# Moving the batch-norm folding of a fused audio-tower kernel from a turn boundary into two turns

## The chip, the cores and the metric

One core of one Trainium2 chip (trn2). The metric is device time in microseconds (us) for one launch, median of several runs; lower is better.

## The reference

`x` is (64, 4, 256). Three stages follow one another, all in float32, with 64 features throughout.

```python
# 1. token stage, per batch row: 8 unrolled steps upwards and downwards
up   = relu(a + shift_r(up)   @ W2.T + b2)      # x8, a = x @ W1.T + b1
down = relu(a + shift_l(down) @ W2.T + b2)      # x8
h = relu(c + (shift_r(up) @ W4.T + b4) + (shift_l(down) @ W4.T + b4))
# 2. attention-like recurrence over layernorm(h), with exponential gates,
#    rms norm and a residual
h = h + attn(layernorm(h))
# 3. mixture of 8 experts on z = layernorm(h), two batch-normed layers each
def bn(h, g, b, m, v): return g * (h - m) * rsqrt(v + 1e-3) + b
h1 = relu(bn(z  @ W1[e] + b1[e], g1, be1, m1, v1))
h2 = relu(bn(h1 @ W2[e] + b2[e], g2, be2, m2, v2))
y  = h2 @ Wo[e] + bo[e]
h  = h + sum_e w[f, e] * y[e]                   # w = softmax(mean_b(z) @ Wr + br)
```

The folding of the title is algebra on the parameters alone: with s = g / sqrt(v + 1e-3) and t = (b - m) * s + be, a batch-normed layer is relu(z @ (W * s) + t). So W1 and W2 are multiplied once by s, and t becomes a bias. The kernel also folds the second layer's t into the output weights (`fwo_t`) and scales the router weights `wr` by 1/64.

## The kernel before

Everything is written out by hand for the five engines: each engine has its own list of instructions, which it runs in order, and semaphores between them. The 64 batch rows are cut into G = 8 groups. The main part is a software pipeline of turns `turn(0)` to `turn(9)` (lines 606 on ScalarE, 996 on TensorE, 1396 on VectorE, 467 on GpSimd). In turn `it` three groups are in work at once: group `it` passes the token stage (`mix`), group `it-1` the recurrence (`att`), and group `it-2` the norm and residual behind it (`late`). The token stage sets the skeleton: first the inputs (line 822), then layers 1 to 7. Before each layer the previous layer's four PSUM banks are evacuated by `relu(it, k)`: for k = 0 to 4 ScalarE takes banks 0 and 2 (line 551) and VectorE banks 1 and 3 (line 1307); for k = 5, 6 and 7 ScalarE takes all four. TensorE's layer k+1 waits for them (line 839). Between these layers lie, at hand-picked places, the steps of the other two groups. TensorE goes through the same list in the same order in each of the turns 2 to 7.

Steps of a turn that matter here, in VectorE's order: `relu(it,0)`, `relu(it,1)`; the normalised input `XC_IS` of the recurrence (line 1410), which waits for ScalarE's inverse deviation (line 643) and on which TensorE's projections wait (line 874); `relu(it,2)`; the scan (line 1420), which waits for ScalarE's logarithm (line 660); much else; the scaled values `V0` (line 1523); and at the end the last token result `HH` (line 1539), which waits for TensorE's last sums (line 953), and the products `HR` (line 1546), which wait for GpSimd's `EO` (line 490) and TensorE. On ScalarE: `relu(it,6)`, `relu(it,7)`, then `LF_UT` (line 734), and at the end its half of `HH` (line 744). The same engine's next turn starts right behind.

The folding stood between `turn(1, ...)` and `turn(2, ...)`: ScalarE computes 1/sqrt(v + eps) as exp(-0.5 ln(.)), once on small columns (lines 752, 754: `bn_s`) and once on rows broadcast over all partitions, 128x1024 (lines 756, 758: `v_rows`, which the profile shows as tile XN). VectorE then makes the columns (lines 1564 to 1577: `bn_s`, `bn_t`, `t2_pos`, `t2_neg`), multiplies the rows into the weights (lines 1580 and 1584: `fw1`, `fw2`), and makes `fwo_t` and `wr` (lines 1586, 1590). The first reader of any of this is TensorE's centring of `fw1` and `wr` between turns 2 and 3 (lines 1150 to 1156); the experts themselves start in turn 8. The rows arrive by four DMAs on SyncE's queue (line 373) and are waited for by count 64 of `rows_loaded`.

Of the kernel before, what the change touches and what calls it, by code (L numbers as in the profile page):

```python
# [7 lines left out]
ALU = mybir.AluOpType  # L8
ACT = mybir.ActivationFunctionType
AX_X = mybir.AxisListType.X  # L10

P = 128
D = 64
T = 256
NB = 64
# [10 lines left out]
EP = E // 2  # L26
# [8 lines left out]
TOK_EPS, RMS_EPS, BN_EPS = 1e-5, 1e-8, 1e-3  # L35
# [11 lines left out]
def build(nc, x, tok_in, tok_W2, tok_W4, Wq, bq, Wk, bk, Wv, bv,  # L47
          Wg, bg, input_bias, norm_scale, Wr, br, W1, b1, g1, be1, m1, v1, W2, b2, g2, be2, m2, v2, Wo, bo, out):
    with ExitStack() as ctx:
# [17 lines left out]
        fw1 = sb("fw1", [P, EP, P])  # L67
        fw2 = sb("fw2", [P, EP, P])
        fwo = sb("fwo", [P, EP, D])
        fwo_sw = sb("fwo_sw", [P, EP, D])  # L70
        fwo_t = sb("fwo_t", [P, EP, P])
        wr = sb("wr", [P, E])
# [6 lines left out]
        bn_s = sb("bn_s", [P, 2, EP])  # L79
        bn_t = sb("bn_t", [P, 2, EP])  # L80
        t2_pos = sb("t2_pos", [P, 2, EP])
        t2_neg = sb("t2_neg", [P, 2, EP])
# [69 lines left out]
        g_rows, v_rows = XN2[:, 6 * PC:7 * PC], XN2[:, 7 * PC:8 * PC]  # L152
# [28 lines left out]
        half = [slice(0, D), slice(D, P)]  # L181
# [36 lines left out]
        def bn_cols(name):  # L218
            i = NV + BN_ROWS.index(name) * EP
            return cols[:, i:i + EP]  # L220
# [10 lines left out]
        ffn_loaded = sem("ffn_loaded")  # L231
# [11 lines left out]
        setup_out = sem("setup_out")  # L243
        derived = sem("derived")
        bn_rs = sem("bn_rs")
        bn_ready = sem("bn_ready")
        rows_loaded = sem("rows_loaded")
        rows_rs = sem("rows_rs")
# [286 lines left out]
        def _(act):  # L535
# [11 lines left out]
            def relu(it, k):  # L547

                for j in range(4) if k in ON_ACT else (0, 2):
                    act.wait_ge(s["mix_mm"], 32 * it + 4 * k + j + 1)  # L550
                    nc.scalar.activation(U3[:, 2 * j:2 * j + 2, 1:T + 1], rowsof(TB[j][:, :]), ACT.Relu)\  # L551
                        .then_inc(s["relu_a"], 1)
# [24 lines left out]
            def att_plain(a, g):  # L577
# [25 lines left out]
                act.wait_ge(q["is"], g + 1)  # L603
                nc.scalar.activation(LI[:, :], LI[:, :], ACT.Exp).then_inc(q["eu"], 1)

            def turn(it, mix, att, late, plain=False):
                a, l = it - 1, it - 2
                gm, ga, gl = (it - G, a - G, l - G) if plain else (it, a, l)
# [106 lines left out]
                            .then_inc(s["e2_out"], 1)  # L715
                if mix:
                    relu(it, 6)
                if late:
                    for h in range(2):
                        act.wait_ge(s["var2_mm"], 2 * l + h + 1)  # L720
                        nc.scalar.activation(RSL[:, hs(h)], QB[2 + h][:, :], ACT.Ln, bias=TOK_EPS).then_inc(s["rs2_ln"], 1)
                    for h in range(2):
                        act.wait_ge(s["rs2_ln"], 2 * l + h + 1)
                        nc.scalar.activation(RSL[:, hs(h)], RSL[:, hs(h)], ACT.Exp, scale=-0.5)\
                            .then_inc(s["rs2_out"], 1)
# [2 lines left out]
                    ahead_h2(3)  # L728
                if mix:
                    relu(it, 7)  # L730
                if att and not plain:
                    for h in range(2):
                        act.wait_ge(s["ut_mm"], 2 * a + h + 1)
                        nc.scalar.activation(LF_UT[:, hs(h)], QB[h][:, :], ACT.Identity).then_inc(s["ut_out"], 1)
                    act.wait_ge(s["ut0_mm"], a + 1)
                    nc.scalar.activation(UT0[:, :], QB[2][:, :], ACT.Identity).then_inc(s["ut0_out"], 1)
# [10 lines left out]
            act.wait_ge(derived, 3)  # L747
            turn(1, True, True, False)

            act.wait_ge(setup_out, 8)  # L750
            for i, n in enumerate(("v1", "v2")):
                nc.scalar.activation(bn_s[:, i, :], bn_cols(n), ACT.Ln, bias=BN_EPS).then_inc(bn_rs, 1)
            act.wait_ge(bn_rs, 2)
            nc.scalar.activation(bn_s[:, :, :], bn_s[:, :, :], ACT.Exp, scale=-0.5).then_inc(bn_rs, 1)
            act.wait_ge(rows_loaded, 64)
            nc.scalar.activation(v_rows, v_rows, ACT.Ln, bias=BN_EPS).then_inc(rows_rs, 1)
            act.wait_ge(rows_rs, 1)
            nc.scalar.activation(v_rows, v_rows, ACT.Exp, scale=-0.5).then_inc(rows_rs, 1)
            turn(2, True, True, True)
            for it in range(3, G):  # L760
                turn(it, True, True, True)
# [494 lines left out]
        def _(dve):  # L1256
# [46 lines left out]
            def relu(it, k):  # L1303

                for j in () if k in ON_ACT else (1, 3):
                    dve.wait_ge(s["mix_mm"], 32 * it + 4 * k + j + 1)
                    nc.vector.tensor_scalar(U3[:, 2 * j:2 * j + 2, 1:T + 1], rowsof(TB[j][:, :]), 0.0, None, ALU.max)\  # L1307
                        .then_inc(s["relu_v"], 1)
# [81 lines left out]
            def range_check():  # L1390
# [2 lines left out]
                dve.wait_ge(range_all, 1)  # L1393
                nc.vector.tensor_scalar(wide_i[:, :], wide_f[0:1, 3:4], WIDEST, None, ALU.is_gt).then_inc(wide_ready, 1)

            def turn(it, mix, att, late, plain=False):
                a, l = it - 1, it - 2
                gm, ga, gl = (it - G, a - G, l - G) if plain else (it, a, l)
# [4 lines left out]
                if mix:  # L1403
                    after(dve, s["fin_mm"], 2 * it)
                    relu(it, 0)
                    relu(it, 1)
                if att:
                    for h in range(2):
                        dve.wait_ge(s["rs_out"], 2 * a + h + 1)
                        nc.vector.tensor_tensor(XC_IS[:, hs(h)], QB[h][:, :], RS_FS[:, hs(h)], ALU.mult)\  # L1410
                            .then_inc(s["xn_out"], 1)
                if mix:
                    relu(it, 2)
                if att and plain:
                    att_plain(ga)
                if att and not plain:
# [98 lines left out]
                if att and not plain:  # L1515
                    scores(a, range(6, 8))
                    for h in range(2):
                        dve.wait_ge(s["proj_mm"], 12 * a + 10 + h + 1)
                        nc.vector.scalar_tensor_tensor(out=V[:, hs(h)], in0=QB[2 + h][:, :], scalar=col("bv"), in1=SQ[:, hs(h)],
                                                       op0=ALU.add, op1=ALU.mult).then_inc(s["u_out"], 1)  # L1520
                    for n in range(SB):
                        dve.wait_ge(s["u_out"], 2 * a + n // 2 + 1)
                        nc.vector.tensor_scalar(V0[:, C * n:C * n + C], V[:, T * n:T * n + C], lam[:, n:n + 1],
                                                math.exp(-REF), ALU.mult, ALU.mult).then_inc(s["u0_out"], 1)
                if mix:
                    relu(it, 7)
                if late and gl < G - 1:
# [29 lines left out]
            nc.vector.tensor_scalar(out_scale, col("norm_scale"), RMS_SCALE ** 0.5, None, ALU.mult)\  # L1557
                .then_inc(derived, 1)
            turn(1, True, True, False)
            dve.wait_ge(setup_out, 8)  # L1560

            dve.wait_ge(bn_rs, 3)
            for i, (gn, bn, mn) in enumerate((("g1", "b1", "m1"), ("g2", "b2", "m2"))):
                nc.vector.tensor_tensor(bn_s[:, i, :], bn_s[:, i, :], bn_cols(gn), ALU.mult).then_inc(bn_ready, 1)
                nc.vector.tensor_tensor(bn_t[:, i, :], bn_cols(bn), bn_cols(mn), ALU.subtract).then_inc(bn_ready, 1)
            dve.wait_ge(bn_ready, 4)
            nc.vector.tensor_tensor(bn_t[:, :, :], bn_t[:, :, :], bn_s[:, :, :], ALU.mult).then_inc(bn_ready, 1)
            dve.wait_ge(bn_ready, 5)
            for i, ben in enumerate(("be1", "be2")):
                nc.vector.tensor_tensor(bn_t[:, i, :], bn_t[:, i, :], bn_cols(ben), ALU.add).then_inc(bn_ready, 1)  # L1570

            dve.wait_ge(bn_ready, 7)
            for e in range(2):
                for k in range(2):
                    nc.vector.tensor_copy(t2_pos[half[e ^ k], k, :], bn_t[half[e], 1, :]).then_inc(t2_ready, 1)
            dve.wait_ge(t2_ready, 4)
            nc.vector.tensor_scalar(t2_neg[:, :, :], t2_pos[:, :, :], -1.0, None, ALU.mult).then_inc(t2_ready, 1)
            dve.wait_ge(ffn_loaded, 16 * N_FFN)
            dve.wait_ge(rows_rs, 2)
            nc.vector.tensor_tensor(v_rows, v_rows, g_rows, ALU.mult).then_inc(rows_out, 1)  # L1580
            dve.wait_ge(rows_out, 1)
            for i, w in enumerate((fw1, fw2)):
                w = w[:, :, :].rearrange("q p c -> q (p c)")
                nc.vector.tensor_tensor(w, w, v_rows[:, 512 * i:512 * i + 512], ALU.mult).then_inc(folded, 1)
            for p in range(EP):
                mm = nc.vector.tensor_scalar(fwo_t[:, p, :].rearrange("q (t d) -> q t d", t=2),
                                             fwo[:, p, :].unsqueeze(1).to_broadcast([P, 2, D]),
                                             bn_t[:, 1, p:p + 1], None, ALU.mult)
            mm.then_inc(folded, 1)
            nc.vector.tensor_scalar(wr[:, :], wr[:, :], 1.0 / NB, None, ALU.mult).then_inc(bn_ready, 1)  # L1590
            turn(2, True, True, True)
            dve.wait_ge(fold_mm, 1)
            nc.vector.tensor_copy(wr[:, :], QB[0][:, 0:E]).then_inc(folded, 1)
# [105 lines left out]
```

## Time and profile before

| | us |
|---|---|
| median of 3 runs (567.32 to 568.85) | 568.5 |
| the profiled execution's own time | 568.22 |
| its span, first to last instruction | 566.5 |
| TensorE busy | 532.1 (94%) |
| VectorE busy | 401.1 (71%) |
| ScalarE busy | 378.4 (67%) |
| mean granted TensorE clock, share of full | 0.970 |

The profile's own time is the span and 1.7 us around it. TensorE is busy nearly throughout, so time lost on it is time lost on the whole; the other engines have room, but their order is fixed.

### The profile page before, as it was taken

The numbers are of one execution on the slowest core, as the hardware profiler recorded it, in microseconds if no ns is written. First come the engines' busy times: TensorE is split into PE (matmuls) and PEld (weight loads), VectorE is DVE, ScalarE is ACT, GpSimd is POOL, SyncE is SP. The second block draws the span as 40 slices with busy tenths as digits, with TensorE's granted clock in tenths as the row PEclk, the third lists the DMA queues.
The fourth block names the chain that finished last, engine by engine and source line by source line (L and its number), as shares of the span: only waits on it lengthen the run. The fifth ranks groups of instructions, "written<-read, shape, count | busy, mean of one in ns | idle before, by whom it ended". The sixth has DMA issues, their size and how long they took to land.

```text
span 566.5 us, 11816 instructions
## 1 busy us (share of the span) xinstructions
PE 532.1 (94%) x4698; PEld 240.7 (42%) x4698; DVE 401.1 (71%) x699; ACT 378.4 (67%) x671; POOL 142.6 (25%) x156
## 2 busy tenths in 40 slices
PE   6999979999999999999999998796999999999994
PEld 5534434454454454454454443243433333333331
DVE  6338867957967967967967946953278888666665
ACT  1668659859859859869869869866345455555551
POOL 9400200250160160160160250240031331313110
PEclk8999989999999999999999999988599999999998
DMA  3440000000000000000000000000001121121122
GB/s 69 88 97 2 1 22 1 2 22 2 1 22 1 2 22 2 1 23 2 1 1 2 1 2 1 0 2 7 1 1 30 28 38 27 31 39 20 20 38 39
DMA packets 41146, 10.05 MB, mean 18 GB/s; under 512 B 39669, under 2 KB 39837, under 8 KB 41085
## 3 DMA queue, kind: packets, MB, share of 16 engines
q1 hardware_dynamic: 39941, 8.32, 8.3%
q0 software_dynamic: 768, 0.69, 0.6%
q8 instruction: 40, 0.66, 0.5%
q10 hardware_dynamic: 376, 0.21, 0.1%
q14 instruction: 21, 0.17, 0.1%
HBM read 4.62 MB, written 4.59 MB: 16 GB/s over the span
## 4 chain that ended last, share of the span: by engine, by line
PE 72%; DVE 16%; ACT 5%; issue 5%; DMA 1%; ACTq 0%; DVEq 0%
PE TB L839 12%; PE TB L973 9%; PE QB L1207 9%; PE TB L981 5%; PE QB L981 4%; PE QB L874 4%; PE TB L953 3%; PE TB L821 3%; PE QB L894 3%; PE QB L901 3%; PE QB L918 3%; PE TB L901 2%; DVE U L1307 2%; ACT LF_UT L656 2%; DVE AT L1326 2%
## 5 line engine op out<-in xcount | busy, mean ns | idle before, releaser
L839 PE MATMUL TB<-U,w2T 64*64 64x512 f32 x896 | 146.8, 608 | 4.4 <-DVE U L1307 4.1
L551 ACT ACTIVATE U<-TB 128x512 f32<-128x512 f32 x176 | 96.8, 596 | 46.4 <-PE TB L821 46.0
L772 ACT ACTIVATE E<-TB,bn_t 128x512 f32<-128x512 f32 x112 | 70.9, 684 | 69.3 <-PE TB L973 69.3
L821 PE MATMUL TB<-X,w_in 42*64 42x512 bf16 x512 | 75.1, 389 | 4.2 <-DMA X<-x_parts_by_row 2.7
L973 PE MATMUL TB<-XN,fw 64*64 64x512 f32 x512 | 71.1, 610 | 3.6 <-issue 3.2
L839 PEld LDWEIGHTS TB<-U,w2T 64*64 64x64 f32 x896 | 49.3, 136 | 43.8 <-issue 17.9
L1307 DVE TENSOR_SCALAR U<-TB 128x512 f32<-128x512 f32 x80 | 52.4, 685 | 17.3 <-PE TB L821 17.3
L874 PE MATMUL QB<-XC_IS,wproj 64*64 64x512 f32 x384 | 61.6, 604 | 2.9 <-ACT LI L665 2.7
L1207 PE MATMUL QB<-E,fwo 64*64 64x512 f32 x224 | 58.0, 590 | 0.8 <-DVE E L1637 0.8
L1207 PE MATMUL QB<-E,fwo_sw 64*64 64x512 f32 x224 | 57.3, 590 | 0.0
L1637 DVE SCALAR_TENSOR_TENSOR E<-QB,t_neg,AT 128x512 f32<-128x512 f32 x54 | 38.1, 747 | 21.8 <-PE QB L981 21.8
L476 POOL TENSOR_TENSOR RSL<-HR,RSL 128x512 f32<-128x512 f32 x14 | 17.6, 1274 | 139.6 <-ACT RSL L683 139.6
L484 POOL TENSOR_TENSOR IK<-NN,M 128x512 f32<-128x512 f32 x16 | 20.1, 1274 | 122.9 <-DVE NN L1511 122.9
L1637 DVE SCALAR_TENSOR_TENSOR E<-TB,t_neg,AT 128x512 f32<-128x512 f32 x56 | 39.4, 746 | 15.0 <-PE TB L981 15.0
L531 POOL TENSOR_TENSOR XC_IS<-XC_IS,HR 128x512 f32<-128x512 f32 x15 | 19.1, 1274 | 102.3 <-DVE XC_IS L1645 102.3
L981 PE MATMUL TB<-E,fw 64*64 64x512 f32 x296 | 42.2, 617 | 0.3 <-ACT H L567 0.2
L821 PEld LDWEIGHTS TB<-X,w_in 42*64 42x64 bf16 x512 | 23.2, 107 | 36.4 <-issue 31.4
L973 PEld LDWEIGHTS TB<-XN,fw 64*64 64x64 f32 x512 | 20.0, 135 | 38.1 <-ACT E L772 23.0
L953 PE MATMUL TB<-U,w4T 64*64 64x512 f32 x128 | 33.7, 598 | 0.1
L1326 DVE TENSOR_TENSOR AT<-QB,causal 128x384 f32<-128x384 f32 x64 | 32.4, 547 | 1.9 <-PE QB L918 1.3
L874 PEld LDWEIGHTS QB<-XC_IS,wproj 64*64 64x64 f32 x384 | 18.8, 131 | 32.6 <-ACT LI L665 10.1
L1207 PEld LDWEIGHTS QB<-E,fwo 64*64 64x64 f32 x224 | 16.9, 133 | 32.2 <-issue 24.6
(252 smaller groups left out, 951.4 us busy)
## 6 DMA issues: line engine op xcount, KB each, us to landing
result<-V SPq DMA_DIRECT2D x64, 64.0 KB, 1.8
X<-x_parts_by_row SPq DMA_DIRECT2D x45, 48.0 KB
XN<-in_ffn_v SPq DMA_DIRECT2D x2, 256.0 KB, 4.6
XN<-in_ffn_g SPq DMA_DIRECT2D x2, 256.0 KB, 8.0
x_parts_by_row<-XN SPq DMA_DIRECT2D x3, 112.0 KB, 2.8
fw<-in_ffn_W POOLq DMA_DIRECT2D x2, 128.0 KB, 4.0
XN<-in_x SPq DMA_DIRECT2D x1, 224.0 KB, 2.8
X<-x_parts_by_row ACTq DMA_DIRECT2D x3, 48.0 KB
```

The source lines that it names most:

```text
L551: nc.scalar.activation(U3[:, 2 * j:2 * j + 2, 1:T + 1], rowsof(TB[j][:, :]), ACT.Relu)\
L772: nc.scalar.activation(H1[i % 2][:, k, :], TB[k][:, :], ACT.Relu, bias=bn_t[:, 0, p:p + 1]).then_inc(b["h1"], 1)
L821: mm = pe.matmul(TB[j][half[out_half], :], w_in[D * r:D * r + KA, 0, :], XB[D * r:D * r + KA, buf, 512 * j:512 * j + 512], start=(k == 0), ...
L839: pe.matmul(TB[j][half[r ^ (j in SWAPPED[k, late])], :], w2T[half[r], D * r:D * r + D], U3[half[r], 2 * j:2 * j + 2, 2 * down:2 * down + T ...
L874: mm = pe.matmul(bank[half[r ^ h], :], wproj[half[r], PROJ[p], :], XC_IS[half[r], hs(h)], start=True, stop=True)
L953: return pe.matmul(TB[j % 2][half[j // 2], :], w4T[half[r], :], U3[half[r], 2 * j:2 * j + 2, 2 * down:2 * down + T], start=False, stop=stop)
L973: mm = pe.matmul(banks[k][half[e], :], fw1[half[r], t % EP, D * e:D * e + D], XN2[half[r], HC * F:HC * F + HC], start=True, stop=True)
L981: mm = pe.matmul(banks[k][half[e ^ k], :], fw2[half[e], t % EP, D * e:D * e + D], hidden[half[e], k, :], start=True, stop=True)
L1207: mm = pe.matmul(QB[r][half[k], :], (fwo, fwo_sw)[k][half[r], p, :], src[half[r], k, :], start=(p == 0), stop=(p == EP - 1))
L1307: nc.vector.tensor_scalar(U3[:, 2 * j:2 * j + 2, 1:T + 1], rowsof(TB[j][:, :]), 0.0, None, ALU.max)\
L1326: nc.vector.tensor_tensor(AT[:, SB * (bb % 2) + bb // 2, :], QB[SCORE_BANK[bb]][:, 0:3 * C], causal[:, :], ALU.mult)\
L1637: nc.vector.scalar_tensor_tensor(out=rowsof(v[:, k, :]), in0=rowsof(bank[k] if bank else v[:, k, :]), scalar=t2_neg[:, k, t % EP:t % EP + ...
```

## The change

The same instructions with the same operands are issued from other places. On ScalarE, the columns' three activations and the rows' Ln move in front of `relu(1,7)`, and the rows' Exp behind it. On VectorE, the columns move to the end of turn 1, in front of the wait for `HH`; the rows' product and the two weight products go between `relu(2,1)` and `XC_IS` of turn 2; `fwo_t` and `wr` go behind `relu(2,2)`. No semaphore, buffer, DMA or TensorE instruction changes.

```diff
@@ ScalarE
+            def deviations():
+                act.wait_ge(setup_out, 8)
+                for i, n in enumerate(("v1", "v2")):
+                    nc.scalar.activation(bn_s[:, i, :], bn_cols(n), ACT.Ln, bias=BN_EPS).then_inc(bn_rs, 1)
+                act.wait_ge(bn_rs, 2)
+                nc.scalar.activation(bn_s[:, :, :], bn_s[:, :, :], ACT.Exp, scale=-0.5).then_inc(bn_rs, 1)
+                act.wait_ge(rows_loaded, 64)
+                nc.scalar.activation(v_rows, v_rows, ACT.Ln, bias=BN_EPS).then_inc(rows_rs, 1)
+            def row_deviations():
+                act.wait_ge(rows_rs, 1)
+                nc.scalar.activation(v_rows, v_rows, ACT.Exp, scale=-0.5).then_inc(rows_rs, 1)
...
                 if mix:
                     relu(it, 6)
+                if it == 1:
+                    deviations()
...
                 if mix:
                     relu(it, 7)
+                if it == 1:
+                    row_deviations()
...
             turn(1, True, True, False)
-            (the same eight lines of waits and activations)
             turn(2, True, True, True)
@@ VectorE
+            def fold_columns():
+                dve.wait_ge(setup_out, 8)
+                dve.wait_ge(bn_rs, 3)
...
+            def fold_rows():
+                dve.wait_ge(ffn_loaded, 16 * N_FFN)
+                dve.wait_ge(rows_rs, 2)
+                nc.vector.tensor_tensor(v_rows, v_rows, g_rows, ALU.mult).then_inc(rows_out, 1)
+                dve.wait_ge(rows_out, 1)
+                for i, w in enumerate((fw1, fw2)):
+                    w = w[:, :, :].rearrange("q p c -> q (p c)")
+                    nc.vector.tensor_tensor(w, w, v_rows[:, 512 * i:512 * i + 512], ALU.mult).then_inc(folded, 1)
+            def fold_out():
+                for p in range(EP):
+                    mm = nc.vector.tensor_scalar(fwo_t[:, p, :]..., bn_t[:, 1, p:p + 1], None, ALU.mult)
+                mm.then_inc(folded, 1)
+                nc.vector.tensor_scalar(wr[:, :], wr[:, :], 1.0 / NB, None, ALU.mult).then_inc(bn_ready, 1)
...
                     relu(it, 0)
                     relu(it, 1)
+                if it == 2:
+                    fold_rows()
                 if att:
                     for h in range(2):
                         dve.wait_ge(s["rs_out"], 2 * a + h + 1)
                         (XC_IS, line 1410)
                 if mix:
                     relu(it, 2)
+                if it == 2:
+                    fold_out()
...
                         (V0, line 1523)
+                if it == 1:
+                    fold_columns()
                 if mix:
                     relu(it, 7)
...
             turn(1, True, True, False)
-            (the same lines, 1560 to 1590)
             turn(2, True, True, True)
```

## Rows read from the trace of the kernel before

**Rows 1.** Waits of TensorE over the span: total us, times, longest us
```profile
PE TB L839 <- DVE U L1307: 4.1, 1, 4.1
```

**Rows 2.** Timeline, TensorE at turn 2's start: start, duration, instruction, idle before
```profile
74.27 0.63 PE L821 MATMUL TB<-X,w_in 42*64 42x512 bf16 x8
...
80.88 0.65 PE L839 MATMUL TB<-U,w2T 64*64 64x512 f32 x2 [4.11 <-DVE U L1307]
```

**Rows 3.** Timeline, ScalarE and VectorE between turns 1 and 2
```profile
72.58 0.30 ACT L752 ACTIVATE bn_s<-cols 128x4 f32<-128x4 f32 x2
...
74.10 1.06 ACT L758 ACTIVATE XN<-XN 128x1024 f32<-128x1024 f32 x1
...
75.07 0.15 DVE L1564 TENSOR_TENSOR bn_s<-bn_s,cols 128x4 f32<-128x4 f32 x1
...
76.81 1.22 DVE L1580 TENSOR_TENSOR XN<-XN 128x1024 f32<-128x1024 f32 x1
...
79.28 0.87 DVE L1586 TENSOR_SCALAR fwo_t<-fwo,bn_t 128x128 f32<-128x128 f32 x4
...
80.14 1.28 DVE L1307 TENSOR_SCALAR U<-TB 128x512 f32<-128x512 f32 x2
```

**Rows 4.** Timeline, VectorE's `XC_IS` of turn 2, and ScalarE's `HH` ending turn 2
```profile
86.98 1.29 DVE L1410 TENSOR_TENSOR XC_IS<-QB,RS_FS 128x512 f32<-128x512 f32 x2 [1.36 <-ACT RS_FS L643]
...
120.33 0.59 ACT L744 ACTIVATE HH<-TB 128x512 f32<-128x512 f32 x1
```

**Rows 5.** Timeline of turn 4, from its first matmul to its `HH`
```profile
166.79 0.63 PE L821 MATMUL TB<-X,w_in 42*64 42x512 bf16 x8
...
167.59 1.28 DVE L1307 TENSOR_SCALAR U<-TB 128x512 f32<-128x512 f32 x2
...
170.74 0.69 DVE L1307 TENSOR_SCALAR U<-TB 128x512 f32<-128x512 f32 x1 [0.39 <-PE TB L821]
...
173.34 1.29 DVE L1410 TENSOR_TENSOR XC_IS<-QB,RS_FS 128x512 f32<-128x512 f32 x2 [1.92 <-ACT RS_FS L643]
...
174.14 2.05 PE L874 MATMUL QB<-XC_IS,wproj 64*64 64x512 f32 x14
...
177.34 2.34 DVE L1420 TENSOR_TENSOR_SCAN NC_<-reset,LF_UT 128x512 f32<-128x512 f32 x2 [1.51 <-ACT LF_UT L660]
...
206.71 0.59 ACT L744 ACTIVATE HH<-TB 128x512 f32<-128x512 f32 x1
```

**Rows 6.** Busy time in stretches (us; PE, PEld, DVE, ACT, POOL; granted clock; DMA)
```profile
83.00:85.00 2.00, 2.00 (x16) 0.87 (x12) 0.56 (x2) 0.48 (x1) 0.00 (x0) 0.54 0.00 0
124.00:125.00 1.00, 0.29 (x8) 0.19 (x10) 0.66 (x2) 0.00 (x0) 0.00 (x0) 1.00 0.00 0
391.50:407.50 16.00, 15.03 (x74) 8.37 (x78) 3.27 (x9) 5.02 (x8) 0.00 (x0) 0.52 0.01 3
```

**Rows 7.** Timeline, turn 1's end: ScalarE's `relu(1,7)` and `LF_UT`, VectorE's `HH` and `HR`
```profile
64.58 2.16 ACT L551 ACTIVATE U<-TB 128x512 f32<-128x512 f32 x4 [1.86 <-PE TB L821]
...
68.86 1.09 ACT L734 ACTIVATE LF_UT<-QB 128x512 f32<-128x512 f32 x2 [2.12 <-PE QB L1099]
...
71.67 0.69 DVE L1539 TENSOR_SCALAR HH<-TB 128x512 f32<-128x512 f32 x1 [2.76 <-PE TB L953]
73.15 0.69 DVE L1546 TENSOR_TENSOR HR<-QB,EO 128x512 f32<-128x512 f32 x1 [0.79 <-PE QB L936]
74.46 0.69 DVE L1546 TENSOR_TENSOR HR<-QB,EO 128x512 f32<-128x512 f32 x1 [0.62 <-PE QB L936]
```

**Rows 8.** Timeline, GpSimd's `EO` in turns 1 and 2
```profile
69.08 2.50 POOL L490 TENSOR_TENSOR EO<-EO,RS_FS 128x512 f32<-128x512 f32 x2 [0.84 <-DVE V_UT L1523]
...
116.11 3.40 POOL L490 TENSOR_TENSOR EO<-EO,RS_FS 128x512 f32<-128x512 f32 x2 [0.84 <-DVE V_UT L1523]
```

**Rows 9.** Tile XN from 28 to 80 us: issue and landing times of the rows' DMAs
```profile
L373 SPq DMA_DIRECT2D XN<-in_ffn_g x2: 432/432/432, 31.0 to 31.5; - x2
...
DMA to landing us min/median/max: 3.7/6.5/8.7
```

More of the change, by code:

```diff
@@ L748, in _ @@
             turn(1, True, True, False)
[L750 to L758, printed above, removed]
             turn(2, True, True, True)
@@ L1394, in range_check @@
                 nc.vector.tensor_scalar(wide_i[:, :], wide_f[0:1, 3:4], WIDEST, None, ALU.is_gt).then_inc(wide_ready, 1)
+            def fold_columns():
+                dve.wait_ge(setup_out, 8)
+                dve.wait_ge(bn_rs, 3)
+                for i, (gn, bn, mn) in enumerate((("g1", "b1", "m1"), ("g2", "b2", "m2"))):
+                    nc.vector.tensor_tensor(bn_s[:, i, :], bn_s[:, i, :], bn_cols(gn), ALU.mult).then_inc(bn_ready, 1)
+                    nc.vector.tensor_tensor(bn_t[:, i, :], bn_cols(bn), bn_cols(mn), ALU.subtract).then_inc(bn_ready, 1)
+                dve.wait_ge(bn_ready, 4)
+                nc.vector.tensor_tensor(bn_t[:, :, :], bn_t[:, :, :], bn_s[:, :, :], ALU.mult).then_inc(bn_ready, 1)
+                dve.wait_ge(bn_ready, 5)
+                for i, ben in enumerate(("be1", "be2")):
+                    nc.vector.tensor_tensor(bn_t[:, i, :], bn_t[:, i, :], bn_cols(ben), ALU.add).then_inc(bn_ready, 1)
+                dve.wait_ge(bn_ready, 7)
+                for e in range(2):
+                    for k in range(2):
+                        nc.vector.tensor_copy(t2_pos[half[e ^ k], k, :], bn_t[half[e], 1, :]).then_inc(t2_ready, 1)
+                dve.wait_ge(t2_ready, 4)
+                nc.vector.tensor_scalar(t2_neg[:, :, :], t2_pos[:, :, :], -1.0, None, ALU.mult).then_inc(t2_ready, 1)
@@ new lines, in fold_rows @@
+            def fold_rows():
[8 more added lines that the diff above has]
+                for p in range(EP):
+                    mm = nc.vector.tensor_scalar(fwo_t[:, p, :].rearrange("q (t d) -> q t d", t=2),
+                                                 fwo[:, p, :].unsqueeze(1).to_broadcast([P, 2, D]),
+                                                 bn_t[:, 1, p:p + 1], None, ALU.mult)
+                mm.then_inc(folded, 1)
+                nc.vector.tensor_scalar(wr[:, :], wr[:, :], 1.0 / NB, None, ALU.mult).then_inc(bn_ready, 1)
@@ L1559, in _ @@
             turn(1, True, True, False)
[L1560 to L1590, printed above, removed]
             turn(2, True, True, True)
```

## The prediction

> **What bounds the kernel now.** I read the waits of TensorE first, since it is busy 94% of the span. Its one long wait in the steady part is 4.1 us, a single time, for a VectorE evacuation into U [rows 1]. The timeline at the start of turn 2 places it: TensorE begins the turn at 74.27, works off what it has, and stands still for 4.11 us until 80.88 [rows 2]. VectorE shows why: from 75.07 to 80.14 it does nothing but the folding, and only then `relu(2,0)` [rows 3]. ScalarE's part of the folding before it runs from 72.58 to the end of the Exp at 75.16 [rows 3].
>
> A turn without that block gives the price. Turn 4 runs the same list: first matmul at 166.79, VectorE's `relu` at 167.59, `XC_IS` at 173.34, `HH` at 206.71 [rows 5]. So in steady state `relu` comes 0.80 us after the turn's first matmul, `XC_IS` 6.55 us after it, and `HH` 33.37 us after `XC_IS`. In turn 2, `relu` comes 80.14 - 74.27 = 5.87 us after the first matmul, `XC_IS` 86.98 - 74.27 = 12.71 us, and `HH` 120.33 - 86.98 = 33.35 us after `XC_IS` [rows 2 to 4]. The whole excess of turn 2 is therefore **12.71 - 6.55 = 6.16 us**, and all of it arises ahead of `XC_IS`. 5.87 - 0.80 = 5.07 us of it is VectorE's late start. The other 1.09 us goes with the granted clock: behind the standstill it is 0.54 from 83 to 85 us, which is nearly all of that time at 1.2 instead of 2.4 GHz [rows 6].
>
> **The change, part by part.**
>
> *Removed: the block between the turns.* If it vanished altogether, turn 2 would become a turn like turn 4: -6.16 us. This counts the lost clock in: without the standstill I take it to stay up, as it did at 1.00 at turn 3's start, where TensorE was busy 0.29 of one microsecond [rows 6].
>
> *ScalarE in turn 1, columns and the rows' Ln.* These four activations ran from 72.58 to the start of the Exp at 74.10, so 1.52 us with their waits [rows 3]. In front of `relu(1,7)` ScalarE idles 1.86 us for TensorE [rows 7]. They fit with 0.3 us to spare: 0. If they missed, `relu(1,7)`, on which TensorE's final sums wait, would be late by the miss; the bound is 0 to 0.4 us. The Trainium skill's page "ScalarE: Activation LUTs", section Rules for kernel authors, budgets about 0.3 us per activation and 0.83 ns per element; three small ones and one of 1024 elements would be an estimated 2.05 us, 0.2 over the gap, and the gain that much smaller. The rows decide here, since they hold these very instructions.
>
> *ScalarE in turn 1, the rows' Exp.* 1.06 us [rows 3] into the 2.12 us that ScalarE idles ahead of `LF_UT` [rows 7]: 0, with 1 us to spare. The waits moved along are met long before: the rows' DMAs are issued by 31.5 and land after at most 8.7 us [rows 9], some 22 us before they are needed at about 63.
>
> *VectorE in turn 1, the columns.* Twelve small instructions, 76.81 - 75.07 = 1.74 us [rows 3]. Ahead of `HH` VectorE idles 2.76 us [rows 7]: 0, with 1 us to spare. Behind the waiting instruction are queued `HH` and `HR`. The columns now run beside GpSimd's `EO` (69.08, 2.50 us), which took 3.40 us in turn 2 [rows 8]. If VectorE's work beside it stretches it by as much as VectorE is busy, it ends at 71.58 + 1.74 = 73.3; the `HR` that needs its second half starts at 74.46, and the one for the first half, then done by 72.1, at 73.15 [rows 7]. Still 0; the cover for the stretch is about 1 us.
>
> *VectorE in turn 2, the rows into the weights.* Three instructions, from 76.81 to the start of the next at 79.28: 2.47 us [rows 3]. They stand between `relu(2,1)` and `XC_IS`. Turn 4's last `relu` there starts at 170.74 and two of them back to back take 1.28 against 0.69 for one, a pitch of 0.59 to 0.61, so VectorE is free at about 171.35. Add 2.47 and `XC_IS` can start at 173.82 instead of 173.34 [rows 5]. **That is 0.48 us late**: the gap is 1.92 and the work does not fit. What is late next is TensorE's projection, which in turn 4 starts at 174.14, 0.1 us behind the end of `XC_IS`'s first half [rows 5]; TensorE has nothing else in its order there, so it idles about half a microsecond. `relu(2,2)` is queued behind, and moves with it. Since everything from `XC_IS` to `HH` took the same 33.35 us in turn 2, where `XC_IS` was 6.16 us late, as in turn 4, nothing behind it makes a delay good. I charge all of it: +0.48. Lower bound 0 (something absorbs it), upper bound 2.47 - 1.36 = 1.1 us, if turn 2 keeps the shorter gap that it has now [rows 4].
>
> *VectorE in turn 2, `fwo_t` and `wr`.* Five instructions, 80.14 - 79.28 = 0.86 us [rows 3], into the 1.51 us ahead of the scan [rows 5]. The scan waits for ScalarE's logarithm, which hangs on the projection and moves by the same 0.48, so the gap stays: 0.
>
> *Queues and readers.* No DMA moves and none is passed. The first reader, TensorE's centring between turns 2 and 3, comes some 40 us later. The function table for Ln and Exp is not changed between the new places, and nothing is reloaded.
>
> **The sum**: -6.16 + 0.48 = -5.68 us. The profiled execution took 568.22 us, 0.3 less than the median 568.5. Against its own time this gives 562.5; against the median, **562.8 us**.
>
> **The rivals.**
>
> *A. All of it hides* (the block costs nothing in its new places). For it: `XC_IS` comes in two halves and TensorE has buffered work in other turns. Against it: the projection starts right behind `XC_IS` now. Time: 568.5 - 6.16 = 562.3 us.
>
> *B. A wait comes back bigger.* `fold_rows` meets the 1.36 us gap, or ScalarE misses its 1.86 us gap, or both: 1.1 + 0.4 us in place of 0.48. For it: the margin on ScalarE is only 0.3 us, and turn 2's gap was never seen without the block. Time: 568.5 - 6.16 + 1.5 = 563.8 us; with TensorE's clock falling once more as it did behind the standstill, another 1.1 us, 564.9.
>
> *C. Slower: the granted clock.* The new idle time ahead of the projection, in mid-turn, lets TensorE fall to 1.2 GHz, and there it stays long, as it does from 391.5 to 407.5 us at a mean of 0.52 [rows 6]. In a stretch where TensorE is the bound, a low stretch like that one loses 16 x 0.48 = 7.7 us; with the 0.48 us of delay that makes 8.2 and the time 568.5 - 6.16 + 8.2 = 570.5 us. It turns the result once the low stretch lasts over 2 x (6.16 - 0.48) = 11.4 us. Against it: 4.11 us of standstill was followed by a low stretch of only some three microseconds, and a larger gap than 0.5 us, at turn 3's start, by none [rows 6]. The Trainium skill's page "TensorE: Matmul & The Clock Gate", part 1 (the HAM clock gate), says that throttled is the default and activity releases it, and that the length of the low stretch varies from run to run with where the monitor stands. By that rule the fall behind the standstill agrees with this trace.
>
> **How the numbers follow.** The forecast with its delay of 0.25 to 0.7 us: 0.60. A: 0.17. B, or a remainder of some other kind that leaves a gain of over 1.7 us: 0.17. C at its full price 0.02; between the two, a gain eaten down to less than 1.7 us, 0.03; a larger gain than A's, 0.01. The runs of before spread from 567.32 to 568.85, so 0.3% (1.7 us) is about what a measurement can tell from no change. Low end: A's 562.3 less the 1.2 us by which the best run lies under the median, 561.1. High end: B's upper value, 564.9 or so. Faster 0.95, same 0.03, slower 0.02.
>
> **What the profile of the changed kernel would show.** TensorE's wait for U of 4.1 us is gone, and the clock is 1.00 from 76 to 87 us. ScalarE's `relu(1,7)` still starts at about 64.6 and `HH` of turn 1 at 71.7 and 72.1, so turn 2's first matmul is at 74.3. VectorE's `relu(2,0)` starts at about 75.1, the rows' product at about 78.8, `XC_IS` at about 81.3, waiting for no one, and TensorE shows a wait of some 0.5 us for it. Turn 2's `HH` on ScalarE is at 114.7. The scan follows an idle time of about 0.6 us, not none. A first matmul of turn 2 later than 74.3 would put the fault in turn 1; `XC_IS` at 80.8 would mean A; `HH` of turn 2 more than 33.4 us behind `XC_IS` would mean that the delay grows, or the clock of C.

## The result and the profile after

The changed kernel takes 562.17 us (median of 4, 560.58 to 562.52) against 568.36 us (median of 4, 567.32 to 568.85); the ratio is 0.9893, 95% interval 0.9865 to 0.9921, so 6.2 us less. Ratios and intervals here are worked out from the single runs, so they are not quite the quotients of the medians. Line numbers up to L606 are those of before; ScalarE's later lines are moved by 15 to 19, TensorE's by 10, VectorE's by 10 to 56.

The profiled execution took 560.58 us, the fastest of the four, so 7.6 us less than that of before. How much of it belongs to the change is read from ScalarE's `HH`, the last step of each turn. Timeline of the kernel after (start, duration, instruction), ScalarE's `HH` of turns 0, 1, 2, 3 and 7:

```profile
33.06 0.60 ACT L763 ACTIVATE HH<-TB 128x512 f32<-128x512 f32 x1 [2.67 <-PE TB L963]
71.62 0.59 ACT L763 ACTIVATE HH<-TB 128x512 f32<-128x512 f32 x1
114.16 0.59 ACT L763 ACTIVATE HH<-TB 128x512 f32<-128x512 f32 x1
158.45 0.59 ACT L763 ACTIVATE HH<-TB 128x512 f32<-128x512 f32 x1
...
326.79 0.59 ACT L763 ACTIVATE HH<-TB 128x512 f32<-128x512 f32 x1
```

From `HH` to `HH`, turn 2 takes 42.54 us. Before, it took 120.33 - 72.10 = 48.23 (the 72.10 is `HH` of turn 1 in the same timeline of before). That is **5.69 us less**, and it is the whole effect of the change: turn 1 takes 38.56 us in both, turn 3 takes 44.29 in both. The rest of the 7.6 us is not the change's: 0.48 us was already there at turn 0's end (33.06 against 33.54), and 1.53 us arose behind turn 7, where both kernels run the same instructions.

TensorE's waits in the kernel after (total us, times, longest us), where [rows 1] had 4.1 us for U:

```profile
PE QB L904 <- DVE HH L1531: 6.1, 8, 2.3
...
PE QB L884 <- DVE XC_IS L1462: 0.4, 2, 0.2
```

The timeline of the kernel after around turn 2's start, with what answers to [rows 2 to 5]:

```profile
73.80 0.63 PE L831 MATMUL TB<-X,w_in 42*64 42x512 bf16 x8
...
74.59 1.28 DVE L1317 TENSOR_SCALAR U<-TB 128x512 f32<-128x512 f32 x2
...
77.74 0.69 DVE L1317 TENSOR_SCALAR U<-TB 128x512 f32<-128x512 f32 x1 [0.39 <-PE TB L831]
...
78.35 1.22 DVE L1431 TENSOR_TENSOR XN<-XN 128x1024 f32<-128x1024 f32 x1
...
79.59 1.29 DVE L1435 TENSOR_TENSOR fw<-fw,XN 128x512 f32<-128x512 f32 x2
...
80.81 1.28 DVE L1462 TENSOR_TENSOR XC_IS<-QB,RS_FS 128x512 f32<-128x512 f32 x2
...
81.54 2.10 PE L884 MATMUL QB<-XC_IS,wproj 64*64 64x512 f32 x14 [0.24 <-DVE XC_IS L1462]
...
84.80 2.34 DVE L1474 TENSOR_TENSOR_SCAN NC_<-reset,LF_UT 128x512 f32<-128x512 f32 x2 [0.65 <-ACT LF_UT L675]
```

`relu(2,0)` comes 0.79 us after the first matmul, as in turn 4. `XC_IS` comes 7.01 us after it, where turn 4 has 6.55: no idle time stands before it in the row, so VectorE came to it straight from the weights. From `XC_IS` to `HH` it is 33.35 us, again as before.

At turn 1's end one thing looks different from what was foreseen. VectorE's columns and GpSimd's `EO` in the kernel after:

```profile
68.58 0.15 DVE L1413 TENSOR_TENSOR bn_t<-cols 128x4 f32<-128x4 f32 x1
68.61 2.50 POOL L490 TENSOR_TENSOR EO<-EO,RS_FS 128x512 f32<-128x512 f32 x2 [0.84 <-DVE V_UT L1577]
68.76 1.14 DVE L1415 TENSOR_TENSOR bn_t<-bn_t,bn_s 128x8 f32<-128x8 f32 x1
...
69.94 1.27 DVE L1418 TENSOR_TENSOR bn_t<-bn_t,cols 128x4 f32<-128x4 f32 x2
...
72.02 0.17 DVE L1425 TENSOR_SCALAR t_neg<-t_pos 128x8 f32<-128x8 f32 x1
72.10 0.68 DVE L1595 TENSOR_SCALAR HH<-TB 128x512 f32<-128x512 f32 x1
```

An instruction that took 0.17 us in the old place takes 1.14 us, and the twelve reach from 68.36 to 72.19. VectorE's `HH` at 72.10 comes behind ScalarE's (71.62); in [rows 7], at 71.67, it came ahead of it (72.10). Still the next turn's first matmul comes 2.18 us behind ScalarE's `HH`, against 2.17 before (73.80 - 71.62, 74.27 - 72.10).

### The profile page after: what moved, and what is told of

Same layout as the page of the kernel before. It is cut to its first block, busy times and chain, and to the rows that moved or that the text cites. A ratio compares the mean times of both kernels' runs of the same rounds, so it can differ in the third digit from the quotient of the medians.

```text
span 558.8 us, 11816 instructions
## 1 busy us (share of the span) xinstructions
PE 527.7 (94%) x4698; PEld 239.5 (43%) x4698; DVE 402.9 (72%) x699; ACT 378.3 (68%) x671; POOL 142.7 (26%) x156
## 4 chain that ended last, share of the span: by engine, by line
PE 72%; DVE 16%; ACT 5%; issue 5%; DMA 1%; ACTq 0%; DVEq 0%
PE TB L849 12%; PE QB L1217 10%; PE TB L983 10%; PE TB L991 5%; PE QB L991 4%; PE QB L884 4%; PE QB L904 4%; PE TB L963 3%; PE TB L831 3%; PE QB L928 3%; PE QB L911 2%; PE TB L911 2%; DVE U L1317 2%; ACT LF_UT L671 2%; DVE AT L1336 2%
## 5 line engine op out<-in xcount | busy, mean ns | idle before, releaser
L849 PE MATMUL TB<-U,w2T 64*64 64x512 f32 x896 | 144.6, 604 | 0.3 <-ACT U L551 0.3
```

The lines of the kernel that those rows point to most:

```text
L849: pe.matmul(TB[j][half[r ^ (j in SWAPPED[k, late])], :], w2T[half[r], D * r:D * r + D], U3[half[r], 2 * j:2 * j + 2, 2 * down:2 * down + T ...
```

## The experiments

Each kernel is the changed one with the edit shown. "Turn 2" is the time between ScalarE's `HH` of turns 1 and 2 in the profile. It comes from one profiled execution of each kernel. At full clock it repeats to 0.02 us wherever the instructions are the same (turn 1, and turns 3 to 7 but for turn 3 of e6), while whole runs of before spread from 563.5 to 571.8 us on the two chips used (a single run of 2898.7 us left out), with medians of 567.15 (e1 to e4) and 567.57 us (e5 to e8). So the terms are read from turn 2, and the times with their intervals stand beside it.

**e1: only ScalarE's part is moved.** VectorE's three helpers are called between the turns again, and no longer within them.

```diff
             turn(1, True, True, False)
+            fold_columns()
+            fold_rows()
+            fold_out()
             turn(2, True, True, True)
```

> Only ScalarE's part is moved into turn 1; all of VectorE's folding stays between the turns. Turn 2 is read as the time from ScalarE's last token result (HH) of turn 1 to that of turn 2: 48.23 us before, 42.54 with the whole change. Theory (VectorE's block alone held the start of turn 2): the block still starts right behind HR, relu(2,0) is 5.1 us late, turn 2 stays at 48.2 us, and the time at about 568.4. Rival (ScalarE's 2.6 us at the boundary were part of the price, since VectorE's first step waited for them): turn 2 is shorter by 0.3 to 2.6 us.

Turn 2 took 47.94 us; the time was 567.03 us, ratio to before 0.9991 (0.9957 to 1.0025): no gain that can be told. Timeline of e1:

```profile
73.57 0.63 PE L831 MATMUL TB<-X,w_in 42*64 42x512 bf16 x8
...
79.43 1.28 DVE L1317 TENSOR_SCALAR U<-TB 128x512 f32<-128x512 f32 x2
...
85.98 1.29 DVE L1460 TENSOR_TENSOR XC_IS<-QB,RS_FS 128x512 f32<-128x512 f32 x2 [1.29 <-ACT RS_FS L658]
```

`relu(2,0)` is 5.86 us behind the first matmul, as in [rows 2, 3], where it is 5.87. `XC_IS` is 12.41 us behind it, against 12.71: the 0.29 us less in turn 2 arise between the two, where the clock is low, and not from ScalarE's work at the boundary. The clock fell sooner in e1: it was 0.82 from 79 to 80 us, while TensorE still stood still (to 80.17), and 1.00 up to 81 us in before, where TensorE had started again at 80.88. So a price of the clock read from one execution is uncertain by some 0.3 us. ScalarE's move is needed for VectorE's, but earns nothing.

**e2: the rows go back in front of turn 2.**

```diff
             turn(1, True, True, False)
+            fold_rows()
             turn(2, True, True, True)
...
-                if it == 2:
-                    fold_rows()
```

> The whole change, but the rows' product and the two weight products go back in front of turn 2's relu(2,0). Theory: relu(2,0) is late by their 2.47 us, all of which reaches the end of the turn, TensorE stands still for about 1.5 us, the clock stays at 1.00, and XC_IS no longer waits for VectorE. Turn 2: 42.09 + 2.47 = 44.6 us, 2.0 more than with the change; time about 564.2. Rival (any standstill there lets the granted clock fall): clock under 0.7 for 2 to 4 us, turn 2 at 45.7 us, time about 565.3.

Turn 2 took 43.94 us, not 44.6; the time was 564.06 us, ratio 0.9939 (0.9902 to 0.9975). Timeline of e2:

```profile
74.07 0.63 PE L831 MATMUL TB<-X,w_in 42*64 42x512 bf16 x8
...
77.32 1.28 DVE L1317 TENSOR_SCALAR U<-TB 128x512 f32<-128x512 f32 x2
78.06 0.65 PE L849 MATMUL TB<-U,w2T 64*64 64x512 f32 x2 [1.66 <-DVE U L1317]
...
79.20 0.60 ACT L551 ACTIVATE U<-TB 128x512 f32<-128x512 f32 x1 [1.54 <-PE TB L831]
...
82.47 1.29 DVE L1460 TENSOR_TENSOR XC_IS<-QB,RS_FS 128x512 f32<-128x512 f32 x2 [1.31 <-ACT RS_FS L658]
```

TensorE stands still for 1.66 us, and the granted clock was 1.00 in every stretch from 74 to 88 us. `relu(2,0)` is 77.32 - 74.07 = 3.25 us behind the first matmul, 2.45 late; `XC_IS` is 8.40 us behind it, only 1.85 late. **0.6 us of the lateness are made good in between.** The ScalarE row shows how. In the kernel after, ScalarE goes through `relu(2,0)`, two pairs of squares and `relu(2,1)` without idling, and comes to the latter 2.68 us after VectorE's `relu(2,0)` (77.27 - 74.59). In e2 it has done its squares while VectorE was busy, waits 1.54 us for TensorE, and takes `relu(2,1)` 1.88 us after VectorE's `relu(2,0)` (79.20 - 77.32). In turn 4 of before ScalarE comes to `relu(4,1)` 2.67 us after VectorE's `relu(4,0)`, without idling. In a normal turn ScalarE is thus itself behind, and a late VectorE hides that.

**e7: the columns too go back.** As e2, with `fold_columns()` in front of `fold_rows()`.

> ScalarE's part and fwo_t stay moved; the columns and the rows go back between the turns, so VectorE's first relu of turn 2 is 4.2 us late. Theory (a late relu costs its lateness less the 0.6 us by which ScalarE is itself behind in a normal turn, and the clock is a separate price): without a fall of the clock XC_IS is 3.6 us late and turn 2 at 45.7 us; with a fall as in the kernel before, another 1.7 us at most, 47.4 us. TensorE stands still for about 3.4 us. Rival (the 6.16 us were 5.07 of lateness and 1.09 of clock, as the prediction had it): 46.3 us without a fall of the clock, 47.4 with it.

Turn 2 took 47.37 us, and the clock fell; the time was 564.73 us, ratio 0.9957 (0.9927 to 0.9987). Timeline of e7:

```profile
71.49 0.63 PE L831 MATMUL TB<-X,w_in 42*64 42x512 bf16 x8
...
76.50 1.28 DVE L1317 TENSOR_SCALAR U<-TB 128x512 f32<-128x512 f32 x2
77.24 0.93 PE L849 MATMUL TB<-U,w2T 64*64 64x512 f32 x2 [3.41 <-DVE U L1317]
...
83.33 1.29 DVE L1460 TENSOR_TENSOR XC_IS<-QB,RS_FS 128x512 f32<-128x512 f32 x2 [1.30 <-ACT RS_FS L658]
```

Busy time of e7 in stretches (the granted clock is third from the end):

```profile
76.00:78.00 2.00, 0.76 (x8) 0.48 (x12) 1.78 (x3) 0.00 (x0) 0.00 (x0) 0.87 0.00 0
78.00:80.00 2.00, 2.00 (x16) 1.06 (x12) 0.51 (x1) 0.60 (x1) 0.00 (x0) 0.50 0.00 0
80.00:82.00 2.00, 2.00 (x20) 0.82 (x16) 0.84 (x2) 0.85 (x2) 0.00 (x0) 0.78 0.00 0
```

`relu(2,0)` is 5.01 us behind the first matmul, 4.21 late; `XC_IS` is 11.84 us behind it, 5.29 late. Without the clock the theory gives 4.21 - 0.6 = 3.6; the other 1.7 us match the withheld clock, 2 x (0.13 + 0.50 + 0.22) = 1.7 us. The sum comes out as put down, but this run alone doesn't tell the theory from its rival: both put the turn at 47.4 us beside a fall of the clock, and the 45.7 and 46.3 us, by which they differ, were for a clock that stays up. What speaks against the rival is e2, and here that its 1.09 us would be less than the clock withheld.

**e5: the rows' product is issued twice.**

```diff
                 dve.wait_ge(rows_rs, 2)
+                nc.vector.tensor_tensor(E1[:, 0:1024], v_rows, g_rows, ALU.mult)
                 nc.vector.tensor_tensor(v_rows, v_rows, g_rows, ALU.mult).then_inc(rows_out, 1)
```

> The whole change, with the rows' product issued once more into an unused buffer, in front of XC_IS of turn 2. Theory (TensorE feels every microsecond by which XC_IS is late): another 1.2 us, so XC_IS starts 8.2 us after the turn's first matmul, TensorE's wait for it grows from 0.24 to about 1.4 us, the clock stays at 1.00, turn 2 is 43.8 us and the time about 563.4. Rival A (part is made good behind XC_IS): turn 2 under 43.4 us. Rival C (the granted clock falls behind a mid-turn wait): turn 2 at 44.5 us or more.

Turn 2 took 43.67 us: 1.13 more than with the change, and 1.13 us is what the added instruction took, from its start at 77.58 to that of the next at 78.71. TensorE's wait grew from 0.24 to 1.38 us:

```profile
81.91 2.10 PE L884 MATMUL QB<-XC_IS,wproj 64*64 64x512 f32 x14 [1.38 <-DVE XC_IS L1463]
```

The clock stayed at 1.00 from 74 to 88 us. So at this point nothing is made good, and this wait of TensorE in mid-turn, 1.38 us, didn't bring the clock down. The time was 564.56 us, ratio 0.9951 (0.9922 to 0.998), which is 1.2 us more than expected and 2.4 us above the change's 562.17; the turns account for 1.13 of these. The last section takes up the rest.

**e3: the rows' work is split over three gaps.** The comments in the edit are explanations, not lines of the kernel.

```diff
                 if it == 2:
-                    fold_out()
+                    fold_weights()      # the two weight products and wr
+                if it == 3:
+                    fold_out()          # fwo_t
...
-            pe.wait_ge(folded, 5)
+            pe.wait_ge(folded, 4)
...
-                pe.wait_ge(folded, 3)   # in bias_out
+                pe.wait_ge(folded, 5)
```

> The rows' product (1.26 us) stays in front of XC_IS, the two weight products and wr (1.33 us) go behind relu(2,2), the four fwo_t go behind relu(3,2). Theory (the change pays 0.46 us because 2.47 us do not fit into a gap of 1.92): XC_IS comes 6.55 us after the turn's first matmul, TensorE shows no wait for it beyond 0.1 us, the scan waits 0.2 us for ScalarE, turn 2 is 42.1 us, and the time 0.45 us lower than with the change. Rival (the 0.46 us are something else, or the scan becomes late instead): turn 2 stays at 42.4 to 42.6 us.

Turn 2 took 42.08 us, 0.46 less than with the change, and as long as turn 4. Timeline of e3:

```profile
77.90 1.22 DVE L1431 TENSOR_TENSOR XN<-XN 128x1024 f32<-128x1024 f32 x1
79.90 1.29 DVE L1465 TENSOR_TENSOR XC_IS<-QB,RS_FS 128x512 f32<-128x512 f32 x2 [0.78 <-ACT RS_FS L658]
...
83.90 2.34 DVE L1479 TENSOR_TENSOR_SCAN NC_<-reset,LF_UT 128x512 f32<-128x512 f32 x2 [0.23 <-ACT LF_UT L675]
```

`XC_IS` starts 6.55 us behind the first matmul (73.35), as in turn 4, and waits for ScalarE again; the scan still does, by 0.23 us. The time was 559.42 us in only 4 runs (557.29 to 562.6), ratio 0.9857 (0.9784 to 0.9929), an interval too wide to tell 0.46 us.

**e4: `EO` waits for the columns.** In turn 1 alone, GpSimd starts `EO` when `t2_neg` is done.

```diff
                     pool.wait_ge(s["u0_out"], SB * a + SB)
+                    if it == 1:
+                        pool.wait_ge(t2_ready, 5)
```

> The whole change, and GpSimd's EO of turn 1 waits for the columns to be finished. Theory (a running GpSimd tensor_tensor keeps VectorE's two-input instructions from starting until it ends): the twelve column instructions take 1.74 us in place of 3.74, none over 0.3 us; VectorE's HH of turn 1 starts 0.9 us earlier, EO starts about 1.5 us later and takes 2.5 us, HR is not late, turn 2 is 42.5 us and the time as with the change. Rival (the long ones are long by themselves, through their waits on one another): bn_t still takes over 1 us. Second rival: EO is too late for HR, and turn 2's first matmul comes later by 0.3 us or more.

Timeline of e4:

```profile
66.33 0.17 DVE L1417 TENSOR_TENSOR bn_t<-bn_t,bn_s 128x8 f32<-128x8 f32 x1
...
67.59 0.17 DVE L1427 TENSOR_SCALAR t_neg<-t_pos 128x8 f32<-128x8 f32 x1
...
67.93 2.51 POOL L492 TENSOR_TENSOR EO<-EO,RS_FS 128x512 f32<-128x512 f32 x2 [2.59 <-DVE t_neg L1427]
```

`bn_t` takes 0.17 us again, and the twelve take 1.83 us from the first's start to the last's end (65.93 to 67.76), against 3.83 with the change. VectorE's `HH` comes 0.43 us ahead of ScalarE's (68.75, 69.18), `HR` waits for TensorE and not for `EO`, and turn 2 is 42.54 us. The time was 561.38 us, ratio 0.9898 (0.9869 to 0.9926), as with the change. So `EO` made the columns slow, and that cost turn 2 nothing.

**e8: eight small copies beside `EO`**, a single run (562.02 us).

```diff
+                for i in range(8):
+                    nc.vector.tensor_copy(E1[:, 8 * i:8 * i + 8], cols[:, 0:8])
                 dve.wait_ge(bn_ready, 4)
```

> The whole change, with eight one-input copies of 128x8 from SBUF to SBUF into an unused buffer in front of the column instruction that waited 1 us. Theory 1 (only instructions with two inputs in SBUF are kept waiting by GpSimd's EO): the eight take under 0.2 us each, some 0.6 us together, bn_t still ends when EO's first half ends, and the columns end when they did. Theory 2 (any SBUF-to-SBUF instruction of VectorE is kept waiting): the first copy lasts until EO's first half ends, about 1.1 us, the next until its second half ends, and the columns end 0.6 us later.

Timeline of VectorE in e8 from 67.9 to 68.5 us:

```profile
67.94 1.26 DVE L1415 COPY E<-cols 128x8 f32<-128x8 f32 x1
```

Timeline of VectorE in e8 from 69.3 to 69.31 us, the copy that follows:

```profile
69.18 1.25 DVE L1415 COPY E<-cols 128x8 f32<-128x8 f32 x1
```

Timeline of GpSimd in e8:

```profile
67.90 2.51 POOL L490 TENSOR_TENSOR EO<-EO,RS_FS 128x512 f32<-128x512 f32 x2 [0.84 <-DVE V_UT L1579]
```

The first copy lasts until 69.20 and the second until 70.43; the two `EO` instructions, 1.27 us each, end at 69.17 and 70.40. The eight take 2.86 us, where one of the six without a wait takes 0.16, and the columns end 4.41 us behind `V0` against 3.75 with the change, 0.66 later. It was Theory 2: an SBUF-to-SBUF copy waits too. Turn 2 stayed at 42.54 us.

**e6: the split of e3, the order of e4, and a later wait for the folded weights.** The edit is shown against e3's kernel, without the part that is e4's.

```diff
                     first_layer(it, buf)
+                if it == 3:
+                    pe.wait_ge(folded, 4)
...
-            pe.wait_ge(folded, 4)
             for it in range(3, G):
```

> The split of e3, the order of e4, and TensorE's wait for the folded weights behind the centring moved from in front of turn 3 to behind turn 3's first eight matmuls, which use other banks. Theory: turn 2 at 42.1 us, turn 3 at 43.8 in place of 44.3 us; time 0.9 to 1.0 us lower than with the change, about 561.2. Rival (VectorE's two copies stand in front of relu(3,0) all the same, so nothing is gained in turn 3): turn 3 at 44.3 us, time 561.7.

Turn 2 took 42.08 us and turn 3 43.87, 0.42 less than the 44.29 of both kernels. In e3 and e4, which lack the later wait, turn 3 took 44.29 too. Timeline of e6:

```profile
116.96 0.63 PE L833 MATMUL TB<-X,w_in 42*64 42x512 bf16 x8
...
117.15 0.68 DVE L1627 COPY fw<-QB 128x512 f32<-128x512 f32 x1
...
117.89 1.19 PE L906 MATMUL QB<-HH,center_mat 64*64 64x512 f32 x8 [0.30 <-DVE fw L1627]
```

The wait of 0.86 us ahead of turn 3's first matmul has become one of 0.30 us behind it. The time was 559.26 us (median of 6, 557.1 to 564.94), ratio 0.9881 (0.9826 to 0.9935). By the turns it is 0.88 us faster than the change; the whole times are too scattered to show that.

## Why the prediction came out right, and where a step was off

**The size.** Forecast for the turn: -5.68 us; measured: -5.69. Forecast time 562.8, measured 562.17. Part of the closeness of the whole time is luck, as stretches that the change doesn't touch vary more than this. So is the agreement to a hundredth of a microsecond in the turn: the price of the low clock in before's turn 2 is from one execution, and e1 shows it 0.29 us smaller.

**The removed block, -6.16 us: right as a sum, wrong in its parts.** The sum came from comparing turn 2 with turn 4, which needs no theory of what happens in between, and e3 confirms it: with all of the rest hidden, turn 2 is 42.08 us, 6.15 less. But the step "5.07 us of it is VectorE's late start, the other 1.09 us goes with the granted clock" failed. e2, where the clock stayed up, shows that of a start 2.45 us late 0.6 us is made good by ScalarE. That it is the same 0.6 of the 5.07 was not measured by itself; if it is, the terms are 5.07 - 0.6 = 4.5 us of lateness and 1.7 us of clock. The second agrees with the clock withheld in before, which was granted 0.86, 0.50 and 0.79 in the three stretches of 2 us from 80 to 86: 2 x (0.14 + 0.50 + 0.21) = 1.7 us. e7 gives the same sum, and e1, with 1.7 us withheld as well, paid 1.4. The rows of before were at hand: 0.54 from 83 to 85 us [rows 6] and the microseconds around it.

**ScalarE in turn 1, cost 0: right.** ScalarE waits 0.49 us for TensorE ahead of `relu(1,7)` and 1.17 us ahead of `LF_UT`; the four activations took 1.5 us. The margin was larger than the 0.3 us forecast. The sum by the budget per activation of the Trainium skill's page "ScalarE: Activation LUTs", section Rules for kernel authors, would have made `relu(1,7)` late, and it was not. The page states its 0.3 us for a bias that is a `[128,1]` pointer, and these four have the number 1e-3 or nothing in its place; here the small ones take 0.2 us each.

**The columns, cost 0: right result, wrong step.** "They fit with 1 us to spare" did not hold: they took 3.74 us, not 1.74, and overran the gap of 2.76, so that `HH` came 0.9 us late. The prediction had looked at what VectorE does to GpSimd's `EO` [rows 8], and not at what `EO` does to VectorE. `EO` was not stretched at all (2.50 us): whichever runs first keeps the other out. e4 and e8 settle it. The kernel before had the same sign already: in its turn 1 the first of the four `V0` instructions (tile V_UT) takes 0.59 us and ends at 68.32, as GpSimd's `IK` does (65.73 to 68.24), where the last takes 0.27.

```profile
67.73 0.59 DVE L1523 TENSOR_SCALAR V_UT<-V,lam 128x128 f32<-128x128 f32 x1
...
68.64 0.27 DVE L1523 TENSOR_SCALAR V_UT<-V,lam 128x128 f32<-128x128 f32 x1
```

The cost was still 0 because TensorE needs VectorE's `HH` only for the centring behind turn 2's first eight matmuls (74.25), and it ended at 72.78. The Trainium skill, page "SBUF — State Buffer", says in its section Summary: rules for kernel authors that when VectorE and GpSimd both need the port pair they share, "the second one to issue **fully blocks** until the first finishes". The rows agree: `bn_t` takes 1.14 us with the change and 0.17 in e4, and in e8 the first two copies end with the two halves of `EO`.

**The rows' product ahead of `XC_IS`, +0.48 us: right.** `XC_IS` came 0.46 us late, and e3 gave 0.46 back. That all of it is felt was argued from turn 2 of before alone; e5 shows it, 1.13 us for 1.13. TensorE's row shows only 0.24 us as its wait, where 0.5 was forecast: the projection starts 7.74 us behind the first matmul against 7.35 in turn 4 [rows 5], and its 14 matmuls then take 2.10 us against 2.05, as if its second half waited too, without a row of its own. The turn's length decides, not the wait's row.

**`fwo_t` and `wr`, cost 0: right.** The scan's idle time went from 1.51 to 0.65 us.

**The rivals.** A (all hides) would have needed turn 2 at 42.1; it was 42.54. B did not occur: `XC_IS` was 0.46 us late and not 1.1, and ScalarE was in time. C, the granted clock, did not: it was 1.00 from 76 to 87 us. In e5 a wait of 1.38 us in mid-turn and in e2 one of 1.66 us at the turn's start passed without a fall of the clock; behind the 3.41 us of e7 it fell.

## What to carry to other kernels

Price a block at a stage's boundary by the same stage without it, a turn against a turn: that holds even where the split into reasons is wrong. Then look for a gap for each moved piece on its own engine; where it is longer than the gap, as 2.47 us in 1.92, what sticks out (here 0.46 us) reaches the bound engine in full, and splitting the work over more gaps gives it back. In choosing a gap, look also at GpSimd: beside one of its instructions a VectorE instruction of 0.17 us from SBUF to SBUF took until GpSimd's ended.

## What the runs showed of the hardware that was not expected

VectorE and GpSimd kept each other out both ways, and for whole instructions. In turn 1 GpSimd was first, and VectorE's small instructions waited up to 1.1 us, copies of 128x8 included. In turn 2 of before VectorE was first (its `XN` at 115.86, `EO` at 116.11), and GpSimd's `EO` took 3.40 instead of 2.50 us [rows 8], all of it in the first half. VectorE instructions that read PSUM were not held up: the pair of `AT` took 1.00 us beside GpSimd's `IK` (at 65.50) and 1.02 without it (at 59.39).

Run to run, the same instructions vary most where the clock is low. The whole time goes with the mean granted clock: the 46 runs of before beside the experiments reach from 563.5 us at 0.979 to 571.8 us at 0.964. From ScalarE's `HH` of turn 7 to the end all of these kernels run the same list, and took 231.9 us in e6 and 237.0 in e5 (233.5 before, 232.0 after). The clock there (third from the end), from 390 to 410 us in e5:

```profile
390.00:410.00 20.00, 20.00 (x85) 10.72 (x89) 4.37 (x11) 5.48 (x9) 0.00 (x0) 0.50 0.00 1
```

The same stretch in e6:

```profile
390.00:410.00 20.00, 19.70 (x140) 9.54 (x143) 9.74 (x18) 7.45 (x12) 2.53 (x2) 0.82 0.00 1
```

At 1.2 GHz throughout, e5's TensorE begins 85 matmul instructions there; e6's, with the clock back at 2.4 GHz for part of it, begins 140. e5's whole time lies further above the change's than its turn 2 does, and its runs had the lower granted clock, 0.972 in the median against 0.976. What sets how long the clock stays low was not tried; it stays open whether the shift of a few microseconds that a change brings plays a part.
